# Row normalisation of a graph attention layer moved from VectorE to ScalarE, with scale and offset from GpSimd

**Profiler page.** How to read it: one execution, slowest core, us unless ns; L and a number is a source line. 1 busy time by engine, 2 the same in 40 slices (tenths; PEclk the granted TensorE clock), 3 DMA queues, 4 the chain that set the end, 5 groups by cost and what they waited for, 6 DMA issues and landing times.

```text
span 1858.3 us, 23955 instructions
## 1 busy us (share of the span) xinstructions
PE 1719.6 (93%) x7766; PEld 760.1 (41%) x7766; DVE 1596.0 (86%) x2437; ACT 1180.7 (64%) x1467; POOL 436.2 (23%) x401
## 2 busy tenths in 40 slices
PE   2599998999989999899998999989998999989997
PEld 0244443444434444344443444434443444434443
DVE  8869989898888988889798997979979899898656
ACT  4877655765667755677566766576665666557532
POOL 3001124120241203412034020431114211241007
PEclk9999999999999999999999999999999999999999
DMA  6997777786787778887777777778677777788414
GB/s 197 272 242 194 193 193 218 215 218 171 212 218 227 194 187 215 215 213 207 188 205 216 224 203 181 222 199 224 186 208 210 212 218 188 193 229 209 107 34 159
DMA packets 613805, 372.30 MB, mean 200 GB/s; under 512 B 416432, under 2 KB 547504, under 8 KB 613680
## 3 DMA queue, kind: packets, MB, share of 16 engines
q1 hardware_dynamic: 613680, 370.76, 74.4%
HBM read 236.45 MB, written 33.55 MB: 145 GB/s over the span
## 4 chain that ended last, share of the span: by engine, by line
issue 33%; PE 24%; DVE 17%; POOL 15%; DMA 5%; SPq 4%; ACT 0%; DVEq 0%; POOLq 0%; ACTq 0%
POOL acc L418 8%; PE main L683 6%; PE main L685 6%; PE main L684 6%; PE proj L662 5%; POOL vareps L423 5%; DMA x_ring<-in_x 4%; DVE prob_lo L872 3%; DVE acc L922 3%; DVE junk_d L776 2%; DVE score L861 2%; SPq L304 2%; DVE x_parts L909 1%; DVE mask L901 1%; POOL part_of L402 1%
## 5 line engine op out<-in xcount | busy, mean ns | idle before, releaser
L683 PE MATMUL main<-val_hi,prob_hi 128*128 128x512 f16 x2032 | 778.9, 383 | 58.9 <-ACT acc L553 50.8
L684 PE MATMUL main<-val_lo,prob_hi 128*128 128x512 f16 x2032 | 777.7, 383 | 0.0
L685 PE MATMUL main<-val_hi,prob_lo 128*128 128x512 f16 x2032 | 777.3, 383 | 0.0
L505 ACT ACTIVATE score<-si,s 128x2048 f32<-128x2048 f32 x124 | 247.3, 1995 | 173.1 <-DVE prob_lo L872 173.1
L662 PE MATMUL proj<-w_hi,xt 128*128 128x512 f16 x1024 | 326.9, 381 | 13.5 <-DMA xt<-x_parts 13.5
L683 PEld LDWEIGHTS main<-val_hi,prob_hi 128*128 128x128 f16 x2032 | 200.2, 99 | 316.8 <-ACT acc L553 60.9
L922 DVE TENSOR_TENSOR acc<-main,acc 128x512 f32<-128x512 f32 x384 | 260.9, 679 | 67.4 <-PE main L685 66.9
L872 DVE TENSOR_TENSOR prob_lo<-score,prob_hi 128x2048 f16<-128x2048 f32 x124 | 290.3, 2341 | 15.2 <-ACT prob_hi L529 15.2
L685 PEld LDWEIGHTS main<-val_hi,prob_lo 128*128 128x128 f16 x2032 | 200.4, 99 | 244.9 <-issue 8.8
L684 PEld LDWEIGHTS main<-val_lo,prob_hi 128*128 128x128 f16 x2032 | 200.4, 99 | 232.9 <-issue 7.7
L861 DVE CUSTOM_DVE_ANT_0 score<-mask_t,score 128x2048 f32<-128x2048 bf16 x124 | 286.2, 2308 | 0.0
(11 more groups left out here) (94 smaller groups left out, 1276.6 us busy)
## 6 DMA issues: line engine op xcount, KB each, us to landing
adj_sb<-in_adj SPq DMA_DIRECT2D x256, 512.0 KB, 4.7
x_ring<-in_x SPq DMA_DIRECT2D x240, 256.0 KB, 3.7
x_sb<-in_x SPq DMA_DIRECT2D x128, 256.0 KB, 5.2
out_y<-acc SPq DMA_DIRECT2D x28, 768.0 KB, 3.6
out_y<-acc SPq DMA_DIRECT2D x22, 512.0 KB, 3.2
prob_hi<-in_x SPq DMA_DIRECT2D x4, 1024.0 KB, 11.2
mask_t<-mask SPq DMA_TRANSPOSE x256, 3.3
xt<-x_parts SPq DMA_TRANSPOSE x128, 3.3
```

What stands on the lines that cost most here:

```text
L505: nc.scalar.activation(score_of(b, t), si[:, :], ACT.Prelu, bias=s2[:, t:t + 1], alpha=ALPHA).then_inc(rect_done, 1)
L683: nc.tensor.matmul(main[k][:, :], ph, val_hi[:, first + j, :], start=(j == 0), stop=False)
L684: nc.tensor.matmul(main[k][:, :], ph, val_lo[:, first + j, :], start=False, stop=False)
L685: last = nc.tensor.matmul(main[k][:, :], pl, val_hi[:, first + j, :], start=False, stop=(j == GT - 1))
```

**Old kernel.**

- time, median of 3 (lowest, highest): 1860.71 us (1859.53, 1861.68)
- profiled execution: time, span: 1860.07 us, 1858.3 us
- TensorE matmuls busy: 1719.6 us, 93%, 7766 instructions
- VectorE busy: 1596.0 us, 86%
- ScalarE busy: 1180.7 us, 64%
- GpSimd busy: 436.2 us, 23%
- VectorE, normalisation (L940), 112 blocks: 141.4 us, mean 1312 ns
- DMA, mean share of 16 engines' span in the main queue: 74.4%

**Task.**

```python
Wh = x @ W                                      # (8, 2048, 512)
e = leaky(s_i[:, :, None] + s_j[:, None, :])    # s_i = Wh @ a1, s_j = Wh @ a2
e = where(adj > 0, e, -9e15)
attention = softmax(e, axis=1)
h = leaky(attention @ Wh)                       # alpha 0.2
out = layernorm(x + h)                          # (v - mean) / sqrt(var + 1e-5), over 512
```

**Modification.** VectorE's `normalise` is gone. GpSimd makes, beside `rstd`, an `offset` = -mean x rstd (two more small instructions per lot), both in two copies that alternate. ScalarE applies them with an activation of scale and bias, after the rectifier of the same step, or, in the last batch, three rows behind it. Some waits follow.

```diff
+        less = sb("less", [P, EM])
+        rstd = sb("rstd", [P, 2, EM])
+        offset = sb("offset", [P, 2, EM])
...
# GpSimd, per lot
                     nc.gpsimd.tensor_scalar(vareps[:, 0:n], mv[:, 0:n, 1], EPS, None, ALU.add).then_inc(rstd_part, 1)
-                    wait(pool, rstd_part, b, len(ENDS), e + 1)
-                    wait(pool, norm_done, b, STEPS, ENDS[e][0])
-                    nc.gpsimd.tensor_tensor(rstd[:, 0:n], vareps[:, 0:n], half[:, 0:n], ALU.pow).then_inc(rstd_done, 1)
+                    nc.gpsimd.tensor_scalar(less[:, 0:n], mv[:, 0:n, 0], -1.0, None, ALU.mult).then_inc(rstd_part, 1)
+                    wait(pool, rstd_part, b, 2 * len(ENDS), 2 * e + 2)
+                    wait(pool, norm_done, b, STEPS, ENDS[e - 1][0] if e else -len(ENDS[-1]))
+                    nc.gpsimd.tensor_tensor(rstd[:, q, 0:n], vareps[:, 0:n], half[:, 0:n], ALU.pow).then_inc(pow_done, 1)
+                    wait(pool, pow_done, b, len(ENDS), e + 1)
+                    nc.gpsimd.tensor_tensor(offset[:, q, 0:n], less[:, 0:n], rstd[:, q, 0:n], ALU.mult).then_inc(rstd_done, 1)
...
# ScalarE
+            def normalise(b, e):
+
+                wait(act, rstd_done, b, len(ENDS), e + 1)
+                for k, t in enumerate(ENDS[e]):
+                    nc.scalar.activation(acc[:, t, :], acc[:, t, :], ACT.Identity, bias=offset[:, e % 2, k:k + 1],
+                                         scale=rstd[:, e % 2, k:k + 1]).then_inc(norm_done, 1)
...
                     for t in ENDS[e]:
                         scale_rows(b, t)
+                e = ends(b, l, 2)
+                if e is not None:
+                    normalise(b, e)
                 rows(l, 2)
...
-            for t in range(STEPS):
-                scale_rows(B - 1, t)
+            for t in range(STEPS + 3):
+                if t < STEPS:
+                    scale_rows(B - 1, t)
+                if t >= 3:
+
+                    n = t - 3
+                    wait(act, last_rstd, 0, 0, n + 1)
+                    nc.scalar.activation(acc[:, n, :], acc[:, n, :], ACT.Identity, bias=offset[:, n % 2, 0:1],
+                                         scale=rstd[:, n % 2, 0:1]).then_inc(norm_done, 1)
...
# VectorE
-            def normalise(b, e):
-                wait(dve, rstd_done, b, len(ENDS), e + 1)
-                for k, t in enumerate(ENDS[e]):
-                    nc.vector.tensor_scalar(acc[:, t, :], acc[:, t, :], mv[:, k, 0:1], rstd[:, k:k + 1],
-                                            ALU.subtract, ALU.mult).then_inc(norm_done, 1)
...
                 rows(l - 1, IT - 1)
-                e = ends(b, l, 2)
-                if e is not None:
-                    normalise(b, e)
```

More of the change, by code:

```diff
@@ L114, in graph_attention_resnorm @@
         vareps = sb("vareps", [P, EM])
-        rstd = sb("rstd", [P, EM])
+        less = sb("less", [P, EM])
+        rstd = sb("rstd", [P, 2, EM])
+        offset = sb("offset", [P, 2, EM])
         half = sb("half", [P, EM])
@@ L196, in graph_attention_resnorm @@
         rstd_part = sem("rstd_part")
+        pow_done = sem("pow_done")
+        last_pow = sem("last_pow")
         rstd_done = sem("rstd_done")
@@ L419, in step @@
                 if e is not None:
-                    n = len(ENDS[e])
+                    n, q = len(ENDS[e]), e % 2
                     wait(pool, bn_done, b, len(ENDS), e + 1)
+                    wait(pool, rstd_done, b, len(ENDS), e)
                     nc.gpsimd.tensor_scalar(vareps[:, 0:n], mv[:, 0:n, 1], EPS, None, ALU.add).then_inc(rstd_part, 1)
-                    wait(pool, rstd_part, b, len(ENDS), e + 1)
-                    wait(pool, norm_done, b, STEPS, ENDS[e][0])
-                    nc.gpsimd.tensor_tensor(rstd[:, 0:n], vareps[:, 0:n], half[:, 0:n], ALU.pow).then_inc(rstd_done, 1)
+                    nc.gpsimd.tensor_scalar(less[:, 0:n], mv[:, 0:n, 0], -1.0, None, ALU.mult).then_inc(rstd_part, 1)
[4 more added lines that the diff above has]
+                    nc.gpsimd.tensor_tensor(offset[:, q, 0:n], less[:, 0:n], rstd[:, q, 0:n], ALU.mult).then_inc(rstd_done, 1)
             pool.wait_ge(wtop_part, 6)
@@ L443, in _ @@
                 if t >= 2:
-                    n = t - 2
+                    n, q = t - 2, t % 2
                     wait(pool, last_bn, 0, 0, n + 1)
                     wait(pool, norm_done, B - 1, STEPS, n - 1)
-                    nc.gpsimd.tensor_scalar(vareps[:, n % 2:n % 2 + 1], mv[:, n % 2, 1:2], EPS, None, ALU.add).then_inc(last_vareps, 1)
-                    wait(pool, last_vareps, 0, 0, n + 1)
-                    nc.gpsimd.tensor_tensor(rstd[:, n % 2:n % 2 + 1], vareps[:, n % 2:n % 2 + 1], half[:, 0:1], ALU.pow).then_inc(last_rstd, 1)
+                    wait(pool, last_rstd, 0, 0, n)
+                    nc.gpsimd.tensor_scalar(vareps[:, q:q + 1], mv[:, q, 1:2], EPS, None, ALU.add).then_inc(last_vareps, 1)
+                    nc.gpsimd.tensor_scalar(less[:, q:q + 1], mv[:, q, 0:1], -1.0, None, ALU.mult).then_inc(last_vareps, 1)
+                    wait(pool, last_vareps, 0, 0, 2 * n + 2)
+                    nc.gpsimd.tensor_tensor(rstd[:, q, 0:1], vareps[:, q:q + 1], half[:, 0:1], ALU.pow).then_inc(last_pow, 1)
+                    wait(pool, last_pow, 0, 0, n + 1)
+                    nc.gpsimd.tensor_tensor(offset[:, q, 0:1], less[:, q:q + 1], rstd[:, q, 0:1], ALU.mult).then_inc(last_rstd, 1)
         @block.scalar
         def _(act):
-            lead(act, hleaky_done)
+            lead(act, hleaky_done, norm_done)
             def take_wa(s):
@@ L748, in _ @@
             dve.sem_inc(freed_vec, IT)
-            lead(dve, bn_done, norm_done)
+            lead(dve, bn_done)
             dve.wait_ge(a_in, 16)
@@ L930, in moments @@
                 wait(dve, bn_part, b, STEPS, ENDS[e][-1] + 1)
-                wait(dve, rstd_part, b, len(ENDS), e)
-                wait(dve, norm_done, b, STEPS, ENDS[e][0])
-                for k in range(len(ENDS[e])):
+                wait(dve, rstd_part, b, 2 * len(ENDS), 2 * e)
+                n = len(ENDS[e])
+                for k in range(n):
                     last = nc.vector.bn_aggr(mv[:, k, :], bn[:, k, :])
                 last.then_inc(bn_done, 1)
-            def normalise(b, e):
-                wait(dve, rstd_done, b, len(ENDS), e + 1)
-                for k, t in enumerate(ENDS[e]):
-                    nc.vector.tensor_scalar(acc[:, t, :], acc[:, t, :], mv[:, k, 0:1], rstd[:, k:k + 1],
-                                            ALU.subtract, ALU.mult).then_inc(norm_done, 1)
             def step(b, l):
@@ L1004, in _ @@
             add_rows(B - 1, END0 - 1, IT - 1)
-            for t in range(STEPS + 3):
+            for t in range(STEPS + 2):
                 if t < STEPS:
                     add_rows(B - 1, END0 + t // IT, t % IT)
-                if 2 <= t <= STEPS + 1:
+                if t >= 2:
                     n = t - 2
@@ L1014, in _ @@
                     wait(dve, bn_part, B - 1, STEPS, n + 1)
-                    wait(dve, last_vareps, 0, 0, n - 1)
-                    wait(dve, norm_done, B - 1, STEPS, n - 1)
+                    wait(dve, last_vareps, 0, 0, 2 * n - 2)
                     nc.vector.bn_aggr(mv[:, n % 2, :], bn[:, n % 2, :]).then_inc(last_bn, 1)
[L1018 to L1022, removed]
 _INS = ["x", "adj", "L0_gnn_W", "L0_gnn_a"]
```

**Predicted.** VectorE was taken to bound the normalising steps, with TensorE's 12.95 us as floor and ScalarE slightly limiting in two. Gaining 66 us over seven batches less 8 at the end gave 58 off 1860.7: 1803 us, range 1772 to 1838.

**After the run.** Faster: a run takes 3.5% less time than it did.

| | before | after |
|---|---|---|
| time, median | 1861.2 us of 4 runs (1859.53 to 1865.54) | 1796.16 us of 4 runs (1794.86 to 1799.29) |
| ratio, 95% interval | | 0.9654 (0.964 to 0.9667) |
| span of the profiled execution | 1858.3 us | 1795.2 us |
| VectorE busy | 1596.0 us | 1508.0 us |
| ScalarE busy | 1180.7 us | 1268.1 us |

A forecast was written before the change was run, and what follows sets the result against it.

The forecast's parts named there:

- 14.6 us per batch are to be had at most: Five normalising steps per batch: VectorE's 79.4 us against TensorE's 64.8, so at most 14.6 us per batch, 102 over seven.
- That leaves VectorE 11.5 us, below TensorE's 12.95: Normalising step: taking 4.31 us of three normalisations out of VectorE's step leaves it 11.5 us, below TensorE's 12.95.
- the 13.2 us that the forecast counted: Length forecast for a normalising step, instead of TensorE's 12.95 us, which leaves a gain of 13.4 us per batch.
- ScalarE has 13.3 us in steps 16 and 17 and becomes the limit by a little: Steps 16 and 17: three more activations make ScalarE 11.05 us; four PSUM copies of about 0.55 make it 13.3.
- Copies of the next batch wait for the stores of the last rows, 4 us per batch off: Steps 18 and 19: ScalarE's copies into acc wait for late stores; 4 us per batch off, leaving 9.4 x 7 = 66.
- a danger that would cost 126 us: SyncE's queue stands at stores, delaying transposes; TensorE waits 3 us in 42 steps: 126 us, about 1892 in all; slower: 0.06.
- GpSimd sets the pace in the last rows at 3.1 us, 8 us later: After the last step: negation and product raise GpSimd's 2.3 us per row to 3.1, above TensorE's 2.59; 16 rows end 8 later.

**Why the prediction was right, and where its steps missed.**

The forecast was 1803 us (1772 to 1838) and faster; the kernel went from 1861.2 to 1796.16 us, ratio 0.9654 (0.964 to 0.9667).

**The main cause.** VectorE was the engine that set the pace while rows were normalised, and the change takes time off it there: a normalising step fell from 16.30 to 13.61 us, and the six of a batch (steps 14 to 19) together from 90.06 to 75.56. With VectorE instructions of the same shape and number, whose result nobody uses, put back into these steps of the changed kernel, and nothing waiting for GpSimd, it took 1849.39 us: 53 of the 65 us were gone again. That the gain was only the wait for GpSimd's power (30.6 us in all) is ruled out by the same run. (TensorE's waits for the transposed x rose by 34 us in it too; the run does not separate them from VectorE's time.) Of the 2.7 us that a normalising step became shorter, 1.46 are VectorE's own work, 0.48 its wait for the power and 0.8 collision with GpSimd's additions, as is worked out below.

**"14.6 us per batch are to be had at most": right, to half a us.** A batch took 224.3 us. With the waits for stores and in SyncE's queue both taken away from the changed kernel it took 210.2 us, with TensorE busy throughout: 14.1 us less. The forecast took TensorE's 60 matmuls a step (12.95 us) as the floor. That steps 14 to 19 gained 14.5 us does not prove it, as VectorE went through four of them in less than 12.95 us, catching up, and stood longer in the step behind.

**"That leaves VectorE 11.5 us, below TensorE's 12.95": wrong.** The forecast took all 4.31 us of the three normalisations off VectorE. VectorE is still busy 13.58 us of the 13.61. Only 1.46 us of the 4.31 are its own work; the rest was a collision with the additions that GpSimd does at that moment. This was measured with GpSimd's addition cut to 64 of 512 columns in the kernel before: the three normalisations took 1.46 us, the step 13.45 us, and the kernel 1772.57 us, with the normalisation still on VectorE. In the changed kernel the additions meet VectorE's mask cast and low part of x instead (1.32, 1.10 and 1.75 us, where 0.68, 0.68 and 0.74 are usual), which by the timeline takes 2.07 us of the 2.85 back. The step still came near the 13.2 us that the forecast counted, but that is luck: it had put the 13.2 down to ScalarE and to what does not return, with VectorE well below.

The Trainium skill, "SBUF — State Buffer", "SBUF: two separate sides", says that VectorE and GpSimd have one pair of SBUF ports in common, which a GpSimd instruction, or a VectorE instruction with two SBUF inputs or in a 2-port mode, takes for its whole length while the other engine waits; two SBUF inputs count only against a GpSimd instruction that reads SBUF. The trace agrees in both directions. VectorE's low part of x, with two SBUF inputs, takes 1.75 us beside the additions and its addition with one input in PSUM stays at 0.68; GpSimd's `vareps` takes 2.19 us when it starts just behind VectorE's score instruction (two SBUF inputs), and 0.24 us at its shortest in the same batches.

**"ScalarE has 13.3 us in steps 16 and 17 and becomes the limit by a little": half borne out.** By VectorE's score instructions step 16 took 11.76 us, with ScalarE busy for 10.48, and step 17 took 12.84, with ScalarE busy for 12.81. So ScalarE fills the second of the two, but in a step no longer than TensorE's 12.95; TensorE stood there for 0.7 us, and it was for the transposed x, whose transpose SyncE issues behind the store. No run takes load off ScalarE in these steps, so what it costs there stays open.

**"Copies of the next batch wait for the stores of the last rows, 4 us per batch off": near in size, too narrow in cause.** 5.0 us per batch are given back in the step after the last normalisation, which went from 14.38 to 19.39 us. The forecast named ScalarE's wait for the stores as the loss, and SyncE's list, which stands at the store with transposes and loads behind it, only as a danger that would cost 126 us. Both bind, side by side, and each hides behind the other. With the stores issued by ScalarE, so that SyncE never stands there, the kernel took 1801.24 us. With the last two lots (blocks 11 to 15 of 16) not stored at all it took 1789.2 us, where 4 us a batch would have been 28. With both, 1768.76 us, and TensorE was busy without a gap through a whole batch (210.16 of 210.16 us). So both together cost 27 us, or 4 us a batch: the size of the forecast term, but neither cause gives it alone. The danger itself was overstated: TensorE's waits for the transposed x went from 13.5 to 20.1 us in all (12 of them once, at the start, in both kernels), not to 126.

**"GpSimd sets the pace in the last rows at 3.1 us, 8 us later": right in mechanism, too large.** The period is 2.75 us against TensorE's 2.59. The negation takes 0.21 us and the product 0.19 (about 0.3 us each from start to start), and the epsilon fell from 0.42 to 0.23 us. With the last batch finished as before, the kernel took 1792.83 us, 3.3 us less; from VectorE's last addition to the end it is 13.8 us in the changed kernel and 10.1 with that edit. Of these 3.7 us the pace makes 2.5 and the longer chain of the very last row 1.1.

**The sum.** 9.5 us x 7 less 3.3 us makes 63 us, measured 65; the forecast had 9.4 x 7 less 8, 58. Of the miss of 6.8 us (1803 against 1796.16) the last rows are 4.7; the rest is not traced. That 9.4 and 9.5 agree so closely is partly luck: the forecast gained 13.4 us in the normalising steps and lost 4, the kernel gained 14.5 and lost 5.0.

**What to carry to other kernels.**

Before an instruction is moved off a full engine, look at what runs on the other engines in the same microseconds: if it is several times slower there than elsewhere in the trace (here 1.44 against 0.52 us), part of its cost is a collision, and some of that can stay behind for the next instruction in its place (here 2.07 of 2.85 us a step). And when a result comes later within a step, follow both the buffers that are freed by it and the queue that waits for it, and take both away before judging either: two waits that run side by side each look worthless when removed alone.

**What was not expected of the hardware.**

- VectorE's 128x512 f32 normalisation took 0.52 us in the last rows and 1.44 us beside GpSimd's addition of the same size (1.37 us), as if the two took turns. The addition of a PSUM and an SBUF tile on VectorE (L922, L951) stayed at 0.68 us beside it.
- GpSimd's instructions on 128x2 or 128x3 elements took several times longer beside some VectorE instructions: the negation 0.23 us in most steps, and 2.73 us when VectorE's low part of the probabilities and the mask cast behind it ran; the product 0.19 us in the last rows, and 1.43 us in the normalising step.
- A store of 512 to 768 KB landed after 3.8 us when SyncE issued it ahead of its transposes, and after 5.2 us (medians) when ScalarE issued it beside them.
